# Three orderings in a four-layer kernel: four row buffers instead of six in the routed experts, and earlier merge steps and another place for the square roots in the gated delta rule

## The chip, the cores and the metric

The kernel runs as one program on one core of a Trainium2 chip. A core has TensorE (PE in the profile; its weight loads are PEld), VectorE (DVE), ScalarE (ACT), GpSimd (POOL) and SyncE (SP), which here issues nearly all DMAs. Each engine works through its own list of instructions in order and waits on semaphores that others raise. The metric is the device time of one execution in microseconds, less is better. Three runs of the kernel before took 4772.33, 4773.20 and 4778.78 us, median 4773.2 us.

## The reference

Two transformer-like layers on 2048 tokens of width 256, each a mixer and a feed-forward part, all with a layer norm before and after and a residual. The first mixer is softmax attention with 16 heads. The first feed-forward part is a mixture of experts, of which each token takes two of 16:

```
topk_w, topk_idx = jax.lax.top_k(softmax(x @ gate_w.T), 2)
gu = jnp.einsum('th,ehj->etj', x, w_gate_up); h = silu(g) * u
y = jnp.einsum('eti,eih,te->th', h, w_down, combine) + _swiglu(x @ shared_gate_up, SI) @ shared_down
```

The second mixer is a gated delta rule with 16 key heads and 32 value heads of 128; a causal convolution of 4 taps and SiLU make q, k, v from the projections, and for each token

```
state = state * exp(g_t);  kv_mem = k_t @ state
delta = (v_t - kv_mem) * b_t;  state = state + k_t x delta;  out_t = q_t @ state
core = norm_w * (out * rsqrt(mean(out * out) + EPS)) * silu(z);  y = core @ w_out
```

The last part is a feed-forward network with weights stored as integers. All of it is float32.

## The kernel before, in words

The phases follow one another. Two of them matter here.

**The routed experts (moe_phase).** The rows of the tokens are scattered by expert into a DRAM array, `rows_dram`, of 47 tiles of 128 rows. First 32 shared units are computed, then the 47 routed tiles. SP loads tile i with `rows_in(i)` into one of 6 buffers, `xg`, and stores its result with `rows_out(i)`. Its loop is `rows_in(i)`, then `rows_out(i - 6)`, so a store always stands six or more tiles behind the load. A DMA on SP's list waits for a semaphore with everything behind it waiting too. TensorE runs a software pipeline: in the pass of unit u it does `turn_x(u + 1)` (transposes the rows of the next tile, and waits for their landing), `up(u)`, `turn_h(u - 1)` and `down(u - 2)`. ScalarE does `copy_x(u + 1)`, SiLU of u and `copy_y(u - 2)`, which raises `y_copied`, what `rows_out` waits for.

**The delta rule (delta_heads).** Tokens are worked in chunks of 128. Four chunks of one key head (with its 2 value heads) make a quad; there are 64 quads. A loop over periods works on four quads at once: n is projected and convolved (front), n - 1 prepared (prep), n - 2 has its 32x32 inverses merged into 128x128 ones (merge), n - 3 runs through the recurrence (rec), one chunk in every 4 of the 16 slots. A table of slots sets the order on TensorE, VectorE and ScalarE; no scheduler moves anything.

The inverses of the diagonal 32x32 blocks are solved by GpSimd, row by row (`solve_row`, two dependent operations for each row, 31 rows). The blocks travel through DRAM: VectorE writes `lm` (`lower`), SP sends it out and back in as `blocks_l` (`blocks_out`), GpSimd starts at its landing (25 rows in this period, `FIRST_ROWS`, and 6 in the next, `LAST_ROWS`, then `flush_blocks`), SP sends the result to `xs_dram` and back as `inverse_t` (`blocks_in`), and TensorE merges. In a period SP's order is `blocks_in(merge)`, then `blocks_out(prep)`.

The merge of a quad is five steps on TensorE: `turn_blocks` (waits for `inverse_t` and for `vr_done`, since `scale_v` of the prepared quad must have read the same PSUM banks), `merge32_left`, `merge32_right`, `merge64_left`, `merge64_right`. Between them ScalarE (`copy_blocks`) and VectorE (`merged32_left` and the others) copy the results out of PSUM.

GpSimd has three other small tasks in each period: `gates`, `norm`, and four times `root(g)`, the power -1/2 of a 128x2 tile. `root(g)` waits for ScalarE's mean square of chunk g (`osc_in`); VectorE's `gate(g)` waits for the root, and it stands on VectorE's list at stage 1 of the next chunk; TensorE's `turn_gated(g)` follows at stage 2.

Of the kernel before, what the change touches and what calls it, by code (L numbers as in the profile page):

```python
# [602 lines left out]
def moe_phase(c, normed, a):  # L603
# [10 lines left out]
    AHEAD = 6  # L614
    with ExitStack() as ctx:
# [27 lines left out]
        xg = [f(f"x_rows{i}", [P, D]) for i in range(AHEAD)]  # L643
# [15 lines left out]
        x_in = [c.sem(ctx, f"moe_x_in{i}") for i in range(AHEAD)]  # L659
# [18 lines left out]
        def _(sp):  # L678
# [55 lines left out]
        def _(pe):  # L734
            def turn_x(u):
                i = u - N_S
                pe.wait_ge(x_in[i % AHEAD], 16 * (i // AHEAD + 1))
                if i >= 2:
                    pe.wait_ge(s["x_copied"], i - 1)
                for k in range(KD):  # L740
                    last = pe.transpose(xt_ps[i % 2][:, k * P:(k + 1) * P], xg[i % AHEAD][:, k * P:(k + 1) * P], c.ident[:, :])
                last.then_inc(s["x_turned"], 1)
# [323 lines left out]

ROOT_ROWS = (28, 18)
# [128 lines left out]
def delta_heads(c, tab, a):  # L1196
# [4 lines left out]
    with ExitStack() as ctx:  # L1201
# [127 lines left out]
        def _(pe):  # L1329
# [172 lines left out]
            for n in PERIODS:  # L1502
                front, prep, merge, rec = quads_of(n)
                for slot in range(SLOTS):
# [24 lines left out]
                    if merge is not None:  # L1529
                        if slot == 8:  # L1530
                            turn_blocks(n, merge)
                        if slot == 10:
                            merge32_left(merge)
                        if slot == 12:
                            merge32_right(merge)
                        if slot in (12, 13):
                            project_z(n, merge, slot - 12)
                        if slot == 14:
                            merge64_left(merge)
                        if slot == 15:  # L1540
                            merge64_right(merge)

        @block.scalar
        def _(act):
# [81 lines left out]
            for n in PERIODS:  # L1626
                front, prep, merge, rec = quads_of(n)
                for slot in range(SLOTS):
# [12 lines left out]
                    if merge is not None and slot == 9:  # L1641
                        copy_blocks(merge)
# [18 lines left out]
        def _(pool):  # L1661
# [45 lines left out]
            for n in PERIODS:  # L1707
                front, prep, merge, rec = quads_of(n)
                if merge is not None:
                    for i in LAST_ROWS:  # L1710
                        solve_row(i)
                    flush_blocks()
                if front is not None:
                    gates(front)
                if prep is not None:
                    norm(prep)
                if rec is not None:
                    root(QC * rec)
                if prep is not None:
                    start_blocks(prep)  # L1720
                for i in FIRST_ROWS:
                    if rec is not None and i in ROOT_ROWS:
                        root(QC * rec + 1 + ROOT_ROWS.index(i))
                    if prep is not None:
                        solve_row(i)
                if rec is not None:
                    root(QC * rec + 3)

        @block.vector
        def _(dve):  # L1730
# [136 lines left out]
            for n in PERIODS:  # L1867
                front, prep, merge, rec = quads_of(n)
                for slot in range(SLOTS):
# [153 lines left out]
```

## Time and profile before

| | |
|---|---|
| three runs, median | 4773.2 us (4772.33 to 4778.78) |
| profiled execution, its own time | 4772.33 us |
| its span in the trace | 4770.4 us |
| routed tiles, TensorE from the first `turn_x` to the last product | about 1312 to 1451 us |
| delta rule, first to last start of a block solve | 1631.22 to 4421.60 us, 64 solves |
| TensorE busy | 3945.3 us, 83% |
| VectorE, ScalarE, GpSimd busy | 3026.3, 2231.8, 2010.8 us |

Line numbers (L1667) are those of the kernel before. In the change they are one lower in the experts and three lower in the delta rule. The busy time of TensorE is that of pipelined matmuls with modelled ends, so full busyness doesn't mean peak. The granted clock (PEclk) is 1.00 at TensorE's full clock and 0.50 at half.

### The profile page before, as it was taken

The numbers are of one execution on the slowest core, as the hardware profiler recorded it, in microseconds if no ns is written. First come the engines' busy times: TensorE is split into PE (matmuls) and PEld (weight loads), VectorE is DVE, ScalarE is ACT, GpSimd is POOL, SyncE is SP. The second block draws the span as 40 slices with busy tenths as digits, with TensorE's granted clock in tenths as the row PEclk, the third lists the DMA queues.
The fourth block names the chain that finished last, engine by engine and source line by source line (L and its number), as shares of the span: only waits on it lengthen the run. The fifth ranks groups of instructions, "written<-read, shape, count | busy, mean of one in ns | idle before, by whom it ended". The sixth has DMA issues, their size and how long they took to land. (4 is left out here: it accounts for less than half of the span.)

```text
span 4770.4 us, 71547 instructions
## 1 busy us (share of the span) xinstructions
PE 3945.3 (83%) x23438; PEld 2510.8 (53%) x23438; DVE 3026.3 (63%) x7155; ACT 2231.8 (47%) x5604; POOL 2010.8 (42%) x4629
## 2 busy tenths in 40 slices
PE   3579999995892588888888988988888888889576
PEld 2323333222551366666666666666666666666444
DVE  4268888862324467677776776776766767767522
ACT  2436666671131345555554554555554555455210
POOL 0000000000203276676676666666667667667200
PEclk7769999995896689999998999999998999999888
DMA  0000000000521101111111111111111111110000
GB/s 27 0 0 1 1 1 1 1 1 3 188 86 48 30 18 33 24 27 32 24 28 30 24 29 30 24 32 26 24 33 26 24 33 26 24 33 18 10 28 18
DMA packets 256235, 127.21 MB, mean 27 GB/s; under 512 B 218514, under 2 KB 240915, under 8 KB 252948
## 3 DMA queue, kind: packets, MB, share of 16 engines
q1 hardware_dynamic: 252820, 114.50, 9.4%
q0 software_dynamic: 3072, 8.39, 0.5%
q8 instruction: 184, 3.01, 0.3%
q14 instruction: 159, 1.30, 0.1%
HBM read 87.22 MB, written 35.39 MB: 26 GB/s over the span
## 5 line engine op out<-in xcount | busy, mean ns | idle before, releaser
L1667 POOL TENSOR_TENSOR dl_blocks_tmp<-dl_blocks_l,dl_blocks_x 128x60 f32<-128x60 f32 (+24 forms) x1984 | 700.2, 353 | 739.1 <-DMA dl_blocks_l<-lm_dram 603.3
L1672 POOL TENSOR_TENSOR dl_blocks_x<-dl_blocks_x,dl_blocks_tmp 128x60 f32<-128x60 f32 (+24 forms) x1984 | 720.8, 363 | 155.4
L550 DVE TENSOR_REDUCE part_max<-mx 128x1 f32<-128x512 f32 x1024 | 636.6, 682 | 80.6 <-PE mx L412 80.5
L1833 DVE SCALAR_TENSOR_TENSOR dl_conv<-dl_raw,dl_weights,dl_conv 128x512 f32<-128x512 f32 x768 | 581.2, 783 | 60.1 <-ACT dl_conv L1601 55.6
L486 ACT ACTIVATE normed_t<-sc 128x1024 f32<-128x1024 f32 x512 | 496.3, 1021 | 221.2 <-PE sc L423 220.9
L1390 PE MATMUL prep<-normed_t,dl_weights 128*128 128x512 f32 x1024 | 536.1, 651 | 17.6 <-DMA dl_weights<-in_w_delta 17.2
L1550 ACT ACTIVATE dl_q_state<-rec_a,t_neg_decay 128x128 f32<-128x128 f32 x512 | 160.5, 364 | 522.4 <-DVE dl_r L1736 522.4
L412 PE MATMUL mx<-k_t,q_t 96*128 96x512 bf16 x1024 | 374.1, 400 | 11.0 <-DVE part_max L550 9.1
L1497 PE MATMUL gate_y_ps<-dl_weights,dl_gated_t 128*128 128x256 f32 x1024 | 322.3, 442 | 34.3 <-ACT dl_gated_t L1556 34.3
L1767 DVE SCALAR_TENSOR_TENSOR dl_gated<-dl_core,dl_out_scale,dl_z_gate 128x128 f32<-128x128 f32 x512 | 174.6, 381 | 256.0 <-POOL dl_out_scale L1705 255.9
L1736 DVE SCALAR_TENSOR_TENSOR dl_r<-rec_a,t_neg_decay,dl_v_scaled 128x128 f32<-128x128 f32 x512 | 155.7, 345 | 243.6 <-PE rec_a L1461 242.9
L423 PE MATMUL sc<-q_t,k_t 99*128 99x512 bf16 x1024 | 304.6, 380 | 0.6
L1390 PEld LDWEIGHTS prep<-normed_t,dl_weights 128*128 128x128 f32 x1024 | 209.2, 214 | 182.2 <-issue 168.2
L395 POOL COPY v_staged<-v 128x256 f32<-128x256 f32 x16 | 6.4, 402 | 703.3 <-PE o_ps L435 703.3
L1600 ACT ACTIVATE dl_raw<-prep 128x512 f32<-128x512 f32 x256 | 153.2, 598 | 316.1 <-PE prep L1390 316.1
L435 PE MATMUL o_ps<-normed_t,v_staged 128*32 128x512 f32 x2048 | 272.8, 605 | 0.4 <-ACT normed_t L486 0.4
L1556 ACT ACTIVATE dl_gated_t<-gate_y_ps 128x256 f32<-128x256 f32 x256 | 99.0, 387 | 354.0 <-PE gate_y_ps L1489 353.7
L1489 PE MATMUL gate_y_ps<-ident,dl_gated 128*128 128x128 f32 x512 | 105.5, 289 | 182.9 <-DVE dl_gated L1767 181.3
L1497 PEld LDWEIGHTS gate_y_ps<-dl_weights,dl_gated_t 128*128 128x128 f32 x1024 | 197.9, 210 | 98.6 <-ACT dl_gated_t L1556 71.1
L1404 PE MATMUL prep<-dl_weights,normed_t 128*128 128x256 f32 x1024 | 248.6, 386 | 0.0
L412 PEld LDWEIGHTS mx<-k_t,q_t 96*128 96x128 bf16 x1024 | 82.6, 97 | 310.2 <-DVE part_max L550 253.8
L1562 ACT ACTIVATE dl_junk<-dl_core 128x128 bf16<-128x128 f32 x512 | 153.4, 301 | 196.9 <-DVE dl_core L1759 196.5
(279 smaller groups left out, 8327.2 us busy)
## 6 DMA issues: line engine op xcount, KB each, us to landing
dl_blocks_l<-lm_dram SPq DMA_DIRECT2D x256, 128.0 KB, 2.6
dl_weights<-in_w_delta SPq DMA_DIRECT2D x16, 1032.0 KB, 5.3
lm_dram<-dl_lm SPq DMA_DIRECT2D x256, 32.0 KB, 1.6
xs_dram<-dl_blocks_x SPq DMA_DIRECT2D x256, 32.0 KB, 2.0
dl_inverse_t<-xs_dram SPq DMA_DIRECT2D x256, 32.0 KB, 1.9
rows_dram<-moe_y_rows SPq DMA_DIRECT2D x1, 6016.0 KB, 22.6
moe_x_rows<-rows_dram SPq DMA_DIRECT2D x47, 128.0 KB, 2.2
back_dram<-moe_y_rows SPq DMA_DIRECT2D x47, 128.0 KB, 1.7
```

What stands on the lines that cost most here:

```text
L412: pe.matmul(bank_of(x)[:, :], QT[0:SPLIT_ROWS, i, qt * P:(qt + 1) * P], KT[0:SPLIT_ROWS, i, b * 512:(b + 1) * 512], start=True, stop=True) ...
L423: last = pe.matmul(sc[u][:, b, :], KT[0:SCORE_ROWS, h, kt * P:(kt + 1) * P], QT[0:SCORE_ROWS, h, (2 * u + b) * BQ:(2 * u + b + 1) * BQ], s ...
L435: last = pe.matmul(o_ps[32 * qb:32 * qb + 32, :], vs[h % 2][:, kt, :], probs[:, kt % 2, qb * BQ:(qb + 1) * BQ], start=(kt == 0), stop=(kt ...
L486: act.activation(probs[:, e % 2, u * 2 * BQ:(u + 1) * 2 * BQ], flat(sc[u][:, :, :]), ACT.Exp, scale=float(DH) ** -0.5).then_inc(s["exp_don ...
L550: dve.reduce_max(part_max[:, t % NT, x[2]:x[2] + 1], bank_of(x)[:, :], AX.X).then_inc(s["ring_read"], 1)
L1390: last = pe.matmul(flat(bank[:, :, :]), proj_w(kh, k, m, 1), x_cols(k, q, 0, QT_), start=(k == 0), stop=(k == KD - 1))
L1404: last = pe.matmul(flat(PB[1 + u][:, 2 * j:2 * j + 2, :]), x_cols(k, q, (2 * u + j) * P, P), proj_w(kh, k, CH, VH), start=(k == 0), stop=( ...
L1497: last = pe.matmul(gy[:, 1, :], gt[g % 2][:, h, :], w_out(kh)[:, h, :], start=(h == 0), stop=(h == VH - 1))
L1667: pool.tensor_tensor(out, L[:, 0:i, i].unsqueeze(1).broadcast_to([P, NM - c0, i]), Xs[:, c0:NM, i:i + 1].broadcast_to([P, NM - c0, i]), AL ...
L1672: pool.tensor_tensor(Xs[:, c0:NM, 0:i], Xs[:, c0:NM, 0:i], out, ALU.add).then_inc(s["solve_step"], 1)
L1767: last = dve.scalar_tensor_tensor(gated[g % 2][:, h, :], on[g % 2][:, h, :], osc[g % 2][:, h:h + 1], zn_[r % 2][:, ch, h, :], ALU.mult, AL ...
L1833: dve.scalar_tensor_tensor(cv[:, m, :], raw[:, m, k:k + QT_], tap(kh, m, k), cv[:, m, :], ALU.mult, ALU.add).then_inc(s["conv_step"], 1)
```

## The change

Three edits, with nothing computed differently.

1. The routed experts have 4 row buffers instead of 6. `rows_in(i)` waits for `x_turned` of tile i - 4 instead of i - 6, and SP's loop is `rows_in(i)`, `rows_out(i - 3)`.
2. The merge steps on TensorE stand two slots earlier: `turn_blocks` in slot 6 (before 8), `merge32_left` 8 (10), `merge32_right` 10 (12), `merge64_left` 12 (14), `merge64_right` 14 (15). ScalarE's `copy_blocks` stands in slot 7 (9). On VectorE `merged32_left` is in slot 9 (11), `merged32_right` in 11 (13), `merged64_left` in 13 (15), and `merged64_right` stays in 15.
3. GpSimd's order around the solve: before, `gates`, `norm`, `root` of chunk 0, start of the blocks, and the roots of chunks 1 and 2 ahead of rows 28 and 18. Now `root` of chunk 0, `norm`, `gates`, `root` of chunk 1, start of the blocks, and `root` of chunk 2 ahead of row 19. The root of chunk 3 stays behind the first rows.

```
-    AHEAD = 6
-                if i >= AHEAD:
-                    sp.wait_ge(s["x_turned"], i - AHEAD + 1)
-                sp.dma_start(xg[i % AHEAD][:, :], ...).then_inc(x_in[i % AHEAD], 16)
+                if i >= 4:
+                    sp.wait_ge(s["x_turned"], i - 3)
+                sp.dma_start(xg[i % 4][:, :], ...).then_inc(x_in[i % 4], 16)
-            for i in range(ROUTED_TILES + AHEAD):
+            for i in range(ROUTED_TILES + 3):
                 if i < ROUTED_TILES:
                     rows_in(i)
-                if i >= AHEAD:
-                    rows_out(i - AHEAD)
+                if i >= 3:
+                    rows_out(i - 3)
...
                     if merge is not None:
+                        if slot == 6:
+                            turn_blocks(n, merge)
                         if slot == 8:
-                            turn_blocks(n, merge)
+                            merge32_left(merge)
                         if slot == 10:
-                            merge32_left(merge)
+                            merge32_right(merge)
                         if slot == 12:
-                            merge32_right(merge)
+                            merge64_left(merge)
                         if slot in (12, 13):
                             project_z(n, merge, slot - 12)
                         if slot == 14:
-                            merge64_left(merge)
-                        if slot == 15:
                             merge64_right(merge)
...
-                if front is not None:
-                    gates(front)
-                if prep is not None:
-                    norm(prep)
                 if rec is not None:
                     root(QC * rec)
                 if prep is not None:
+                    norm(prep)
+                if front is not None:
+                    gates(front)
+                if rec is not None:
+                    root(QC * rec + 1)
+                if prep is not None:
                     start_blocks(prep)
-                for i in FIRST_ROWS:
-                    if rec is not None and i in ROOT_ROWS:
-                        root(QC * rec + 1 + ROOT_ROWS.index(i))
-                    if prep is not None:
+                    for i in FIRST_ROWS:
+                        if rec is not None and i == 19:
+                            root(QC * rec + 2)
                         solve_row(i)
```

What this does to three lists of instructions:

SP where the first rows of the routed tiles are loaded (`moe_x_rows0` to `5` are the row buffers, `moe_y_rows` those of the results), before:

```order
L692 DMA moe_x_rows4<-rows_dram 128x256
L692 DMA moe_x_rows5<-rows_dram 128x256
L692 DMA moe_x_rows0<-rows_dram 128x256 [waits moe_x_turned]
L696 DMA back_dram<-moe_y_rows0 128x256 [waits moe_y_copied]
L692 DMA moe_x_rows1<-rows_dram 128x256 [waits moe_x_turned]
```

and now:

```order
L691 DMA moe_x_rows2<-rows_dram 128x256
L691 DMA moe_x_rows3<-rows_dram 128x256
L695 DMA back_dram<-moe_y_rows0 128x256 [waits moe_y_copied]
L691 DMA moe_x_rows0<-rows_dram 128x256 [waits moe_x_turned]
L695 DMA back_dram<-moe_y_rows1 128x256 [waits moe_y_copied]
L691 DMA moe_x_rows1<-rows_dram 128x256 [waits moe_x_turned]
```

Before, seven loads stand ahead of the store of tile 0; now four do. The load of tile k stood behind the store of tile k - 7, and stands behind that of tile k - 4.

GpSimd from the flush of one solve to the first rows of the next (`dl_out_scale` is a root, `dl_norm_k` is `norm`, `dl_g_upto` is `gates`), before:

```order
L1685 TENSOR_SCALAR dl_blocks_x<-dl_blocks_x 128x256 [waits dn_solve_step]
L1700 TENSOR_TENSOR dl_g_upto<-t_g,t_upto 128x1024 [waits dn_d_mm]
L1692 TENSOR_TENSOR dl_norm_k<-dl_nsq,t_half 128x4 [waits dn_vr_done,dn_scal]
L1705 TENSOR_TENSOR dl_out_scale<-dl_out_scale,t_mhalf 128x2 [waits dn_osc_in]
L1679 COPY dl_blocks_x<-t_unit 128x256 [waits dn_x_out]
L1667 TENSOR_TENSOR dl_blocks_tmp<-dl_blocks_l,dl_blocks_x 128x31 [waits dn_l_in,dn_solve_step]
```

and now:

```order
L1682 TENSOR_SCALAR dl_blocks_x<-dl_blocks_x 128x256 [waits dn_solve_step]
L1702 TENSOR_TENSOR dl_out_scale<-dl_out_scale,t_mhalf 128x2 [waits dn_osc_in]
L1689 TENSOR_TENSOR dl_norm_k<-dl_nsq,t_half 128x4 [waits dn_vr_done,dn_scal]
L1697 TENSOR_TENSOR dl_g_upto<-t_g,t_upto 128x1024 [waits dn_d_mm]
L1702 TENSOR_TENSOR dl_out_scale<-dl_out_scale,t_mhalf 128x2 [waits dn_osc_in]
L1676 COPY dl_blocks_x<-t_unit 128x256 [waits dn_x_out]
L1664 TENSOR_TENSOR dl_blocks_tmp<-dl_blocks_l,dl_blocks_x 128x31 [waits dn_l_in,dn_solve_step]
```

A second root now stands ahead of the wait for the blocks (`dn_l_in`), and one fewer behind it.

TensorE in slots 6 to 8 of a period (`gate_y_ps<-ident` is `turn_gated`, `merge_ps<-ident,dl_inverse_t` is `turn_blocks`, `gate_y_ps<-dl_weights` is `project_out`, `rec_a<-dl_state` opens a chunk), before:

```order
L1489 MATMUL gate_y_ps<-ident,dl_gated 128x128 [waits dn_y_added,dn_gated_done]
L1489 MATMUL gate_y_ps<-ident,dl_gated 128x128
L1497 MATMUL gate_y_ps<-dl_weights,dl_gated_t 128x256 [waits dn_w_scaled,dn_gt_copied]
L1497 MATMUL gate_y_ps<-dl_weights,dl_gated_t 128x256
L1390 MATMUL prep<-normed_t,dl_weights 128x512 [waits dn_attn_done,dn_landed1]
L1390 MATMUL prep<-normed_t,dl_weights 128x512
L1460 MATMUL rec_a<-dl_state,dl_kq 128x256 [waits dn_state_done]
L1461 MATMUL rec_a<-dl_state,dl_kq 128x256
L1416 MATMUL merge_ps<-ident,dl_inverse_t 128x128 [waits dn_merge_out,dn_vr_done,dn_y_in]
```

and now:

```order
L1486 MATMUL gate_y_ps<-ident,dl_gated 128x128 [waits dn_y_added,dn_gated_done]
L1486 MATMUL gate_y_ps<-ident,dl_gated 128x128
L1413 MATMUL merge_ps<-ident,dl_inverse_t 128x128 [waits dn_merge_out,dn_vr_done,dn_y_in]
L1413 MATMUL merge_ps<-ident,dl_inverse_t 128x128 x3
L1413 MATMUL merge_ps<-ident,dl_inverse_t 128x128 [waits dn_merge_out,dn_vr_done]
L1413 MATMUL merge_ps<-ident,dl_inverse_t 128x128 x3
L1494 MATMUL gate_y_ps<-dl_weights,dl_gated_t 128x256 [waits dn_w_scaled,dn_gt_copied]
```

The transposes with their waits for `vr_done` and `y_in` have moved from behind the first products of the third chunk to ahead of `project_out` in slot 7.

## Rows read from the trace of the kernel before

**Rows 1.** Waits, whole span: engine, line, waited for: us, times, longest.
```profile
POOL dl_blocks_tmp L1667 <- DMA dl_blocks_l<-lm_dram: 603.3, 64, 11.3
```

**Rows 2.** Windows: busy us of PE, PEld, DVE, ACT, POOL (instructions), clock, DMA.
```profile
140.00:300.00 160.00, 90.32 (x476) 58.94 (x476) 47.71 (x133) 80.80 (x143) 3.79 (x10) 0.73 0.00 0
1320.00:1440.00 120.00, 120.00 (x509) 71.69 (x509) 30.93 (x128) 45.44 (x128) 0.00 (x0) 1.00 0.31 90
3022.00:3023.00 1.00, 1.00 (x3) 0.82 (x4) 0.63 (x1) 0.00 (x0) 0.76 (x4) 0.50 0.00 0
```

**Rows 3.** Timeline of one routed tile: start us, us, engine, line, operation.
```profile
1360.11 0.44 PE L741 MATMUL moe_xt_ps<-ident,moe_x_rows 128*128 128x128 f32 x2
...
1362.94 0.44 PE L741 MATMUL moe_xt_ps<-ident,moe_x_rows 128*128 128x128 f32 x2
1363.05 0.38 ACT L838 ACTIVATE moe_y_rows<-moe_y_ps 128x256 f32<-128x256 f32 x1 [0.96 <-PE moe_y_ps L783]
...
1363.82 0.43 SPq L692 DMA_DIRECT2D moe_x_rows<-rows_dram  x1
```

**Rows 4.** The tile view of `moe_x_rows`: its landings.
```profile
DMA to landing us min/median/max: 2.0/2.2/4.0
```

**Rows 5.** Timeline of TensorE, `up` of shared units at half and at full clock.
```profile
1233.47 2.55 PE L752 MATMUL moe_gu_ps<-moe_w_gate_up,normed_t 128*128 128x352 f32 x4
...
1237.48 1.45 PE L752 MATMUL moe_gu_ps<-moe_w_gate_up,normed_t 128*128 128x352 f32 x4
```

**Rows 6.** Timeline of GpSimd: the first solve's start, one period, the last start.
```profile
1631.22 0.36 POOL L1667 TENSOR_TENSOR dl_blocks_tmp<-dl_blocks_l,dl_blocks_x 128x31 f32<-128x31 f32 x1 [8.32 <-DMA dl_blocks_l<-lm_dram]
...
3002.11 0.71 POOL L1705 TENSOR_TENSOR dl_out_scale<-dl_out_scale,t_mhalf 128x2 f32<-128x2 f32 x1
...
3003.43 0.30 POOL L1667 TENSOR_TENSOR dl_blocks_tmp<-dl_blocks_l,dl_blocks_x 128x54 f32<-128x54 f32 x1
3003.82 0.63 POOL L1672 TENSOR_TENSOR dl_blocks_x<-dl_blocks_x,dl_blocks_tmp 128x54 f32<-128x54 f32 x1
...
3024.83 0.71 POOL L1705 TENSOR_TENSOR dl_out_scale<-dl_out_scale,t_mhalf 128x2 f32<-128x2 f32 x1
...
3029.60 1.08 POOL L1685 TENSOR_SCALAR dl_blocks_x<-dl_blocks_x 128x256 f32<-128x256 f32 x1
...
3044.01 0.25 POOL L1667 TENSOR_TENSOR dl_blocks_tmp<-dl_blocks_l,dl_blocks_x 128x31 f32<-128x31 f32 x1 [8.80 <-DMA dl_blocks_l<-lm_dram]
...
4421.60 0.25 POOL L1667 TENSOR_TENSOR dl_blocks_tmp<-dl_blocks_l,dl_blocks_x 128x31 f32<-128x31 f32 x1 [9.41 <-DMA dl_blocks_l<-lm_dram]
```

**Rows 7.** Timeline of SP in two periods: start, us of the issues.
```profile
2855.69 1.81 SPq L1313 DMA_DIRECT2D dl_inverse_t<-xs_dram  x4
2858.51 1.78 SPq L1292 DMA_DIRECT2D lm_dram<-dl_lm  x4
...
3034.60 1.81 SPq L1313 DMA_DIRECT2D dl_inverse_t<-xs_dram  x4
3036.51 1.95 SPq L1292 DMA_DIRECT2D lm_dram<-dl_lm  x4
```

**Rows 8.** Timeline of VectorE and ScalarE in the same period.
```profile
3003.43 1.56 DVE L1833 SCALAR_TENSOR_TENSOR dl_conv<-dl_raw,dl_weights,dl_conv 128x512 f32<-128x512 f32 x2
3035.28 1.11 DVE L1815 SCALAR_TENSOR_TENSOR dl_lm<-dl_attn,dl_s,prep 128x128 f32<-128x128 f32 x4
3038.36 1.27 DVE L1802 TENSOR_TENSOR dl_v_scaled<-merge_ps,dl_norm_k 128x512 f32<-128x512 f32 x2
3038.60 0.29 ACT L1566 ACTIVATE dl_out_scale<-dl_meansq,dl_q_eps 128x2 f32<-128x2 f32 x1
```

**Rows 9.** Timeline of TensorE: the stops of the same period.
```profile
3020.67 1.24 PE L1451 MATMUL merge_ps<-dl_inverse,dl_merge 64*64 64x64 f32 x16 [1.66 <-DVE dl_merge L1837]
...
3036.38 0.38 PE L1489 MATMUL gate_y_ps<-ident,dl_gated 128*128 128x128 f32 x2
...
3047.43 0.44 PE L1489 MATMUL gate_y_ps<-ident,dl_gated 128*128 128x128 f32 x2 [2.44 <-DVE dl_gated L1767]
```

More of the change, by code:

```diff
@@ L642, in moe_phase @@
         expert_at = f("tile_expert_at", [1, ROUTED_TILES], I32)
-        xg = [f(f"x_rows{i}", [P, D]) for i in range(AHEAD)]
+        xg = [f(f"x_rows{i}", [P, D]) for i in range(4)]
         xt = [f(f"x_t{i}", [P, KD, P]) for i in range(2)]
@@ L658, in moe_phase @@
         s = {n: c.sem(ctx, "moe_" + n) for n in names}
-        x_in = [c.sem(ctx, f"moe_x_in{i}") for i in range(AHEAD)]
+        x_in = [c.sem(ctx, f"moe_x_in{i}") for i in range(4)]
         y_out = [c.sem(ctx, f"moe_y_out{i}") for i in range(4)]
@@ L689, in rows_in @@
             def rows_in(i):
-                if i >= AHEAD:
-                    sp.wait_ge(s["x_turned"], i - AHEAD + 1)
-                sp.dma_start(xg[i % AHEAD][:, :], a["rows_dram"][i * P:(i + 1) * P, :]).then_inc(x_in[i % AHEAD], 16)
+                if i >= 4:
+                    sp.wait_ge(s["x_turned"], i - 3)
+                sp.dma_start(xg[i % 4][:, :], a["rows_dram"][i * P:(i + 1) * P, :]).then_inc(x_in[i % 4], 16)
             def rows_out(i):
@@ L736, in turn_x @@
                 i = u - N_S
-                pe.wait_ge(x_in[i % AHEAD], 16 * (i // AHEAD + 1))
+                pe.wait_ge(x_in[i % 4], 16 * (i // 4 + 1))
                 if i >= 2:
@@ L740, in turn_x @@
                 for k in range(KD):
-                    last = pe.transpose(xt_ps[i % 2][:, k * P:(k + 1) * P], xg[i % AHEAD][:, k * P:(k + 1) * P], c.ident[:, :])
+                    last = pe.transpose(xt_ps[i % 2][:, k * P:(k + 1) * P], xg[i % 4][:, k * P:(k + 1) * P], c.ident[:, :])
                 last.then_inc(s["x_turned"], 1)
@@ L1065 @@
 LAST_ROWS = range(6, 0, -1)
-ROOT_ROWS = (28, 18)
 SOLVE_STEPS = 2 + 2 * (BLK - 1)
@@ L1640, in _ @@
                             exponents(prep, slot - 2)
-                    if merge is not None and slot == 9:
+                    if merge is not None and slot == 7:
                         copy_blocks(merge)
@@ L1719, in _ @@
                 if prep is not None:
+                    norm(prep)
[4 more added lines that the diff above has]
+                if prep is not None:
                     start_blocks(prep)
-                for i in FIRST_ROWS:
-                    if rec is not None and i in ROOT_ROWS:
-                        root(QC * rec + 1 + ROOT_ROWS.index(i))
-                    if prep is not None:
+                    for i in FIRST_ROWS:
+                        if rec is not None and i == 19:
+                            root(QC * rec + 2)
                         solve_row(i)
+                elif rec is not None:
+                    root(QC * rec + 2)
                 if rec is not None:
@@ L1898, in _ @@
                     if merge is not None:
+                        if slot == 9:
+                            merged32_left(merge)
                         if slot == 11:
-                            merged32_left(merge)
+                            merged32_right(merge)
                         if slot == 13:
-                            merged32_right(merge)
-                        if slot == 15:
                             merged64_left(merge)
```

## The prediction

> **What bounds the kernel now.** I read the page first, then the waits, then the timelines of all engines over one routed tile and one period of the delta rule; the reader should look in each for the engine that never waits, or waits only for its own past.
>
> In the routed tiles that is TensorE: between 1320 and 1440 us it is busy 120.00 of 120.00 us at clock 1.00 [rows 2]. A tile takes 1362.94 - 1360.11 = 2.83 us from one `turn_x` to the next [rows 3]. SP's load of rows is hidden: seven are issued ahead of the first store.
>
> In the delta rule GpSimd's largest wait is the landing of the blocks: 603.3 us in 64 waits [rows 1]. The 63 periods between the first start, 1631.22, and the last, 4421.60, are 44.29 us each [rows 6]. The period shown is a ring through GpSimd, SP and DMA alone: the solve ends at 3029.60 + 1.08 = 3030.68, SP sends the result out and issues `inverse_t` until 3034.60 + 1.81 = 3036.41, sends `lm` at 3036.51, and GpSimd restarts at 3044.01 [rows 6, 7]. VectorE had `lm` ready at 3035.28 + 1.11 = 3036.39 [rows 8], so its chain ties with SP. In 19 of the 63 periods SP waits for it: the period at 2855.69 shows `lm` sent 1.01 us after SP was free instead of 0.10 [rows 7]. TensorE has stops in the period: 2.44 us for VectorE's gate, which waits for the root behind the block landing, and 1.66 us for a merge copy [rows 9]; the clock right behind the latter is 0.50 [rows 2].
>
> **Edit 1, the row buffers.** The load of tile k now stands on SP directly behind the store of tile k - 4. That store waits for `copy_y(k - 4)`, which follows `down(k - 4)`, the last thing TensorE does ahead of `turn_x(k)`. So the load can't be issued before TensorE is at the point of needing it. For k = 4 to 46, 43 tiles, TensorE waits for a whole trip. From `turn_x` to the issue of the load behind the store: 1363.82 - 1360.11 = 3.71 us [rows 3]; from there to landing 2.2 us [rows 4]; with 0.1 us for the semaphore (my allowance) a tile takes 6.0 us instead of 2.83, were the clock to stay full.
>
> It won't stay full. TensorE would be busy 2.83 of 6.0 us, 47%. The stage at 140 to 300 us has TensorE busy 90.32 of 160 us, 56%, at a mean clock of 0.73 [rows 2]. At 0.73 the 2.83 us become 3.88, 1.05 more: 7.0 us for a tile. Edit 1 costs 43 x (7.0 - 2.83) = 179 us. Bounds: full clock and the fastest landing, 43 x (3.71 + 2.0 - 2.83) = 124 us. All at half clock: `up` takes 2.55 us instead of 1.45 [rows 5], 1.76 times; 2.83 x 0.76 = 2.2 more for the tile, so 43 x (6.0 + 2.2 - 2.83) = 231 us. I take 7.0, from the stage whose busy share is nearest.
>
> The Trainium skill (TensorE: Matmul & The Clock Gate, HAM oscillation) says that a loop whose products are shorter than its wait for a transfer starts every pass on the throttled clock. By that rule the tiles would lie at the 8.2 us end; whether it holds throughout is a rival below. No row here shows this loop with such a stop.
>
> **Edit 3, the roots.** Three roots lie inside the ring before, two after. The one taken out, at 3002.11, took 0.71 us [rows 6]. It goes to where GpSimd is idle: ScalarE has its input at 3038.60 + 0.29 = 3038.89 [rows 8], the root ends near 3039.6, and the landing is at 3044.01 [rows 6], 4.4 us later, room for the short copy between too. If that cover went, the root would cost the same 0.7 again. `gates` moves 1.9 us later and is needed a period later. 63 x 0.7 = 44 us gained. The bound above is 1.0 us for the root, what one took under a convolution: 63 us; below, nothing.
>
> VectorE's gate of chunk 1 no longer waits behind the landing, so the 2.44 us stop of TensorE goes, and with the merge steps further apart (edit 2) the 1.66 us stop goes too. These are off the ring except in the 19 periods in which VectorE's `lm` is late: 19 x 0.91 = 17 us gained if it is in time from now on.
>
> **Edit 2, the merge.** `turn_blocks` in slot 6 must wait for `vr_done`, at 3038.36 + 1.27 = 3039.63, and for `inverse_t`, issued until 3036.41 (landing about 3038). TensorE is there at 3036.38 + 0.3 [rows 9]. So it stops for some 2.3 us to the first transposes and 2.9 to the last, and at half clock behind that: about 4.5 us in all, against 4.1 us of stops and half-clock stretches behind them that are removed. TensorE's list without stops is about 36 us of the 44, so I expect it to run ahead of GpSimd again and to wait once more, for the root of chunk 3: that stands at 3024.83 in the ring, 5 us ahead of the solve's end [rows 6], and TensorE will be there some 2 us early. From that root to `lm` the way was 3036.39 - 3025.54 = 10.9 us with 1 us of slack in it; with half-clock products it comes out even with SP's 3036.41. So I expect a ring bound by GpSimd and SP, with `lm` late now and then.
>
> One thing is given back. GpSimd's operations take about twice as long under a convolution on VectorE: 0.63 us for a 128x54 one at 3003.82, against 0.30 for its neighbour at 3003.43 [rows 6, 8]. Before, one of the 12 convolutions fell into GpSimd's idle time; with slot 8 later on TensorE it falls into the solve: 0.33 x 63 = 21 us lost.
>
> Delta rule: -44 - 17 + 21 = -40 us. Bounds: -80 (root at 1.0, `lm` never late, nothing given back), and +20 (`lm` late by 0.9 us in all 63 periods, 40 more than before: -44 + 40 + 21 = +17).
>
> **Sum.** The profiled execution took 4772.33 us, 1.9 beyond its span, and 0.9 below the median of the runs. 4772.3 + 179 - 40 = 4911 us, 4912 against the median.
>
> **Rivals.**
> - *The clock stays low in all routed tiles*, as the skill's rule has it. For it: 3.1 us of idleness in each tile, more than the 1.66 us behind which the clock was 0.50 [rows 2, 9]. Against: at half clock TensorE is busy 5.0 of 8.2 us, 61%, more than in the stage with 0.73. Time: 4772 + 231 - 40 = 4963.
> - *The clock stays full there.* For it: the gap is regular and the work between is dense. Against: rows 2. Time: 4772 + 43 x (6.0 - 2.83) - 40 = 4868.
> - *The merge stop becomes the ring's bound.* Place: TensorE in slot 6, waiting for `vr_done`. Price: with 2.9 us there, 2 us at the root of chunk 3 and half clock behind both, the path from the root to `lm` grows by up to 1.7 us beyond SP; 63 x 1.6 = 100, less 40. It decides if the granted clock falls behind both stops in every period. Time: about 4772 + 179 + 60 = 5011.
> - *The rows arrive in time, and only the delta rule changes:* faster. Four buffers would suffice if the load of tile k stood one store further ahead, or if `copy_y(k - 4)` ended 2.6 us ahead of `turn_x(k)`. Place: SP behind the store; it decides from a load issued 2.3 us before TensorE comes to it. For it: the whole load is only 2.2 us. Against: the order of SP's list, and `copy_y` starting 0.11 us after the next `turn_x` [rows 3]. Time: 4772 - 40 = 4732.
>
> **How the numbers follow.** Forecast 0.58; clock all low 0.14; clock full 0.14; merge bound 0.10; rows in time 0.04. The range 4840 to 4985 holds the forecast, both cases of the clock, and leaves out the last two. Runs of this kernel can tell 0.2%, 9.5 us. Only the last case is faster: 0.04. To come out within 9.5 us the rows would have to arrive in time with no gain in the delta rule: 0.01. Slower: 0.95.
>
> **What the profile after would show.** Step by step: TensorE waiting for `moe_x_rows` 43 times, some 3 us each, a tile every 7 us, clock near 0.75 in this stage, and the stage about 180 us longer. In the delta rule: no wait of the gate of chunk 1 for its root; TensorE waiting in slot 6 for `inverse_t` or for `v_scaled`; a period of 43.7 us; GpSimd's solve, from landing to flush, some 0.4 us shorter. I am wrong if the tiles stay at 2.8 us, or if the period of the delta rule is above 44.3.

## The result, and the profile after

The changed kernel took 5020.4 us (median of 4 runs, 5009.3 to 5026.08), against 4774.24 us (4 runs) of the kernel before beside it: a ratio of 1.0511, 95% interval 1.0491 to 1.0532, 246 us slower. The forecast was 4912 with a range up to 4985: the direction was right, the size too small, and the time lies outside the range.

The profiled execution took 5005.56 us (span 5003.6), 233 us more than that of before, so it shows nearly all of the difference. I read it in the order in which I had read the one before. First the routed tiles: the summary of TensorE's transposes of rows (duration min/median/max in ns, then first and last start), the landings of the rows, and TensorE's waits (total us, times, longest).

```profile
L740 PE MATMUL moe_xt_ps<-ident,moe_x_rows x94: 272/421/477, 1312.5 to 1661.8; 128*128 128x128 f32 x94
...
DMA to landing us min/median/max: 2.1/2.2/2.4
...
PEld moe_xt_ps L740 <- DMA moe_x_rows<-rows_dram: 151.6, 43, 3.8
PE moe_xt_ps L740 <- DMA moe_x_rows<-rows_dram: 129.9, 43, 3.2
```

The 43 waits are there, 3.0 us each. The timeline of one tile (start us, us, engine, line, operation, in brackets the idle time before it and what ended it):

```profile
1407.07 0.69 PE L740 MATMUL moe_xt_ps<-ident,moe_x_rows 128*128 128x128 f32 x2 [2.97 <-DMA moe_x_rows<-rows_dram]
1407.56 2.55 PE L759 MATMUL moe_gu_ps<-moe_w_gate_up,moe_x_t 128*128 x4
1412.08 0.38 ACT L837 ACTIVATE moe_y_rows<-moe_y_ps 128x256 f32<-128x256 f32 x1 [1.62 <-PE moe_y_ps L782]
1412.49 0.32 SPq L695 DMA_DIRECT2D back_dram<-moe_y_rows  x1
1412.85 0.43 SPq L691 DMA_DIRECT2D moe_x_rows<-rows_dram  x1
1415.09 0.69 PE L740 MATMUL moe_xt_ps<-ident,moe_x_rows 128*128 128x128 f32 x2 [3.05 <-DMA moe_x_rows<-rows_dram]
```

This is the chain of the prediction: copy of the result, store, load, landing, `turn_x`. A tile takes 1415.09 - 1407.07 = 8.02 us instead of 2.83 [rows 3]. The trip from issue to landing is 2.24 us, as forecast; what is longer is the way from `turn_x` to the issue: 1412.85 - 1407.07 = 5.78 us instead of 3.71. TensorE's products are longer: `up` takes 2.55 us, its half-clock length [rows 5]. The windows (us; busy us of PE, PEld, DVE, ACT and POOL; granted clock, DMA share, GB/s) of the whole stretch, of one tile's work, of the wait behind it, and of the wait ahead of it:

```profile
1320.00:1600.00 280.00, 174.24 (x430) 96.53 (x429) 26.23 (x108) 38.90 (x108) 0.00 (x0) 0.64 0.11 33
1407.10:1412.00 4.90, 4.90 (x12) 2.71 (x12) 0.73 (x3) 0.70 (x2) 0.00 (x0) 0.56 0.00 0
1412.10:1415.00 2.90, 0.00 (x0) 0.00 (x0) 0.00 (x0) 0.36 (x1) 0.00 (x0) 0.97 0.32 90
1404.20:1407.00 2.80, 0.00 (x0) 0.00 (x0) 0.00 (x0) 0.32 (x1) 0.00 (x0) 0.50 0.30 94
```

The mean clock of the stretch is 0.64, but in this tile the products ran at 0.56, and most of the full clock was granted while TensorE stood still. Over the whole stretch the trace gives 0.57 for the time in which TensorE was busy and 0.76 for the time in which it was idle, and in each of the 43 tiles that wait, `turn_x` starts at 0.50.

Then the delta rule. Its largest waits, its first, one middle and its last start of a solve with the roots of one period, and SP's issues:

```profile
POOL dl_out_scale L1702 <- ACT dl_out_scale L1563: 340.8, 74, 12.0
POOL dl_blocks_tmp L1664 <- DMA dl_blocks_l<-lm_dram: 293.5, 64, 9.8
PE gate_y_ps L1486 <- DVE dl_gated L1767: 144.7, 64, 8.0
PE merge_ps L1413 <- DMA dl_inverse_t<-xs_dram: 131.0, 35, 21.1
PE merge_ps L1413 <- issue: 88.7, 29, 3.2
...
1854.72 0.25 POOL L1664 TENSOR_TENSOR dl_blocks_tmp<-dl_blocks_l,dl_blocks_x 128x31 f32<-128x31 f32 x1 [9.61 <-DMA dl_blocks_l<-lm_dram]
...
4603.62 0.70 POOL L1702 TENSOR_TENSOR dl_out_scale<-dl_out_scale,t_mhalf 128x2 f32<-128x2 f32 x1 [6.11 <-ACT dl_out_scale L1563]
4608.10 0.25 POOL L1664 TENSOR_TENSOR dl_blocks_tmp<-dl_blocks_l,dl_blocks_x 128x31 f32<-128x31 f32 x1 [3.43 <-DMA dl_blocks_l<-lm_dram]
4618.85 0.75 POOL L1702 TENSOR_TENSOR dl_out_scale<-dl_out_scale,t_mhalf 128x2 f32<-128x2 f32 x1 [0.37 <-ACT dl_out_scale L1563]
4632.79 0.71 POOL L1702 TENSOR_TENSOR dl_out_scale<-dl_out_scale,t_mhalf 128x2 f32<-128x2 f32 x1
4637.41 1.12 POOL L1682 TENSOR_SCALAR dl_blocks_x<-dl_blocks_x 128x256 f32<-128x256 f32 x1
4651.85 0.25 POOL L1664 TENSOR_TENSOR dl_blocks_tmp<-dl_blocks_l,dl_blocks_x 128x31 f32<-128x31 f32 x1 [5.23 <-DMA dl_blocks_l<-lm_dram]
...
4597.80 1.80 SPq L1310 DMA_DIRECT2D dl_inverse_t<-xs_dram  x4
4601.07 1.78 SPq L1289 DMA_DIRECT2D lm_dram<-dl_lm  x4
```

GpSimd's wait for the blocks [rows 1] has halved, 603.3 to 293.5 us, but the period is no shorter: the idle time now stands ahead of the root that was moved, 340.8 us. The first solve starts 1854.72 - 1631.22 = 223.5 us later than before [rows 6]: that is edit 1. From there to the last start it takes 2797.13 us, 63 periods of 44.40, against 44.29 [rows 6]: 7 us more where I forecast 40 less. SP's last two rows show `lm` sent 1.47 us after `inverse_t` was issued instead of 0.10, the lateness of [rows 7], which should have gone.

### The profile page after: what moved, and what is told of

The parts are those of the page before. It is cut to its first block and busy times, and to the rows that moved or that the text cites. A ratio compares the mean times of both kernels' runs of the same rounds, so it can differ in the third digit from the quotient of the medians.

```text
span 5003.6 us, 71485 instructions
## 1 busy us (share of the span) xinstructions
PE 4020.0 (80%) x23438; PEld 2524.0 (50%) x23438; DVE 3040.1 (61%) x7155; ACT 2235.9 (45%) x5604; POOL 2045.4 (41%) x4629
## 5 line engine op out<-in xcount | busy, mean ns | idle before, releaser
L1664 POOL TENSOR_TENSOR dl_blocks_tmp<-dl_blocks_l,dl_blocks_x 128x60 f32<-128x60 f32 (+24 forms) x1984 | 730.0, 368 | 434.2 <-DMA dl_blocks_l<-lm_dram 293.5
L1387 PE MATMUL prep<-normed_t,dl_weights 128*128 128x512 f32 x1024 | 514.2, 628 | 18.1 <-DMA dl_weights<-in_w_delta 17.3
L1494 PE MATMUL gate_y_ps<-dl_weights,dl_gated_t 128*128 128x256 f32 x1024 | 340.3, 464 | 2.8 <-ACT dl_gated_t L1553 2.8
L1702 POOL TENSOR_TENSOR dl_out_scale<-dl_out_scale,t_mhalf 128x2 f32<-128x2 f32 x256 | 190.6, 745 | 355.2 <-ACT dl_out_scale L1563 340.8
L1767 DVE SCALAR_TENSOR_TENSOR dl_gated<-dl_core,dl_out_scale,dl_z_gate 128x128 f32<-128x128 f32 x512 | 206.2, 442 | 167.8 <-POOL dl_out_scale L1702 167.7
L1413 PE MATMUL merge_ps<-ident,dl_inverse_t 128*128 128x128 f32 x512 | 111.7, 384 | 219.8 <-DMA dl_inverse_t<-xs_dram 131.0
L924 DVE TENSOR_TENSOR moe_hidden<-moe_silu,moe_gu_ps 128x176 f32<-128x176 f32 x79 | 26.6, 338 | 380.2 <-ACT moe_silu L847 380.2
L1494 PEld LDWEIGHTS gate_y_ps<-dl_weights,dl_gated_t 128*128 128x128 f32 x1024 | 221.0, 233 | 64.5 <-ACT dl_gated_t L1553 18.7
```

The costliest lines, as they stand in the source:

```text
L1387: last = pe.matmul(flat(bank[:, :, :]), proj_w(kh, k, m, 1), x_cols(k, q, 0, QT_), start=(k == 0), stop=(k == KD - 1))
L1494: last = pe.matmul(gy[:, 1, :], gt[g % 2][:, h, :], w_out(kh)[:, h, :], start=(h == 0), stop=(h == VH - 1))
L1664: pool.tensor_tensor(out, L[:, 0:i, i].unsqueeze(1).broadcast_to([P, NM - c0, i]), Xs[:, c0:NM, i:i + 1].broadcast_to([P, NM - c0, i]), AL ...
L1767: last = dve.scalar_tensor_tensor(gated[g % 2][:, h, :], on[g % 2][:, h, :], osc[g % 2][:, h:h + 1], zn_[r % 2][:, ch, h, :], ALU.mult, AL ...
```

## The experiments

Medians of 4 to 7 runs; the kernel before ran on the same chip in each comparison. "Edit 1" are the row buffers, "edit 2" the merge steps, "edit 3" the roots.

**Each edit alone.** The kernel before with one of the edits, line for line as in the change.

*Edit 1 alone.*

> The kernel before with the row buffers and SP's order of the change alone (4 buffers, store lag 3). Theory (loads behind stores, and a falling clock, carry the whole loss): 43 tiles wait about 3 us each, a tile takes 8.0 to 8.4 us, the stage is 223 to 240 us longer, time about 5010, the period of the delta rule unchanged at 44.3. Rival (the delta rule carries a part of the 246 us of the medians that the one profile doesn't show): less, 4990 or below.

4992.84 us (4988.81 to 4995.49), ratio 1.0465 [1.0450, 1.0479]: 222 us lost. That is 17 us under the 5010 expected: a tile takes 7.9 us in the mean, not 8.0 to 8.4. The delta rule is untouched, 44.24 us a period. Edit 1 alone costs nine tenths of what the change costs.

*Edit 2 alone.*

> The kernel before with the earlier merge steps alone; roots stay ahead of rows 28 and 18. Theory (the early transposes stop TensorE in slot 6 and the stop for the root of chunk 1 remains): slower, period 44.3 to 45, time +10 to +40, about 4795. Rival (a merge step is off the ring, GpSimd and SP set the period): no change, 4774.

4785.46 us (4778.27 to 4791.99), ratio 1.0032 [1.0019, 1.0044]: 15 us lost, in the range expected. The solve is 0.44 us longer.

*Edit 3 alone.*

> The kernel before with the new places of the roots alone. Theory of the prediction: one root of 0.7 us less in the ring in 63 periods, and no stop for chunk 1: 30 to 44 us faster, about 4735. Rival (GpSimd's solve gets as much slower through VectorE's work in it as it saves by the root): sum of the 64 solves unchanged at 30.4 us each, time 4774.

4690.5 us (4687.14 to 4695.20), ratio 0.9833 [0.9820, 0.9847]: 80 us gained, where I expected 30 to 44, and the fastest kernel of the study that leaves no work out.

*Edits 2 and 3.*

> Merge and roots of the change, row buffers as before. Theory (from the two traces: period 44.40 instead of 44.29): +7 us, 4781, the solve 30.4 us. Rival (interaction with the clock after the long stops, so that the medians differ more than the profiles): +20 or more.

4782.52 us (4779.60 to 4793.47), ratio 1.0031 [1.0020, 1.0042]: 12 us lost. If the two added up, it would be -80 + 15 = -65; they don't, by 77 us. So edit 2, which costs 15 alone, costs 92 beside edit 3. The miss in the delta rule is here.

**Edit 1: number of buffers or order on SP?** Six buffers, with the store loop of the change:

```
-            for i in range(ROUTED_TILES + AHEAD):
+            for i in range(ROUTED_TILES + 3):
...
-                if i >= AHEAD:
-                    rows_out(i - AHEAD)
+                if i >= 3:
+                    rows_out(i - 3)
```

> Six row buffers, with the order of the change on SP (store of tile i - 3 behind the load of tile i). Theory (order alone): the same as the change of the buffers alone, about 4993. Rival (buffers): near 4775.

4998.87 us (4998.35 to 5000.07), ratio 1.0470 [1.0453, 1.0488]: the whole loss with all six buffers. And four buffers, with the store one tile later (`AHEAD = 4`, nothing else):

> The kernel before with 4 row buffers, but with its own loop on SP (rows_out(i - 4)): the load of tile k stands behind the store of tile k - 5, one tile further ahead. Theory (SP's order makes the loss, not the number of buffers): the trip of 6.0 us is spread over two tiles, 3.0 to 3.1 us for a tile, +8 to +15 us, about 4783. Rival (four buffers are too few in any order): a tile at 5 us or more, above 4850.

4793.39 us (4785.37 to 4797.25), ratio 1.0037 [1.0022, 1.0051]: 19 us lost of 222. The rows of TensorE and SP show that in these tiles a load is issued 2.24 us ahead of the `turn_x` that needs it, as long as a trip takes:

```profile
1381.27 0.43 SPq L692 DMA_DIRECT2D moe_x_rows<-rows_dram  x1
1383.51 0.44 PE L741 MATMUL moe_xt_ps<-ident,moe_x_rows 128*128 128x128 f32 x2
1384.39 0.43 SPq L692 DMA_DIRECT2D moe_x_rows<-rows_dram  x1
1386.63 0.44 PE L741 MATMUL moe_xt_ps<-ident,moe_x_rows 128*128 128x128 f32 x2 [0.20 <-DMA moe_x_rows<-rows_dram]
```

The four buffers cost nearly nothing; that the load stands behind the store of the tile just computed costs nearly all.

**Edit 1: the trip or the clock?** Edit 1 with filler products into an unused half of a PSUM tile ahead of TensorE's wait for the rows of tiles 4 to 46, so that TensorE is busy while it waits. First nine fillers:

```
                 i = u - N_S
+                for _ in range(9 if i >= 4 else 0):
+                    pe.matmul(xt_ps[i % 2][:, D:2 * D], c.ident[:, :], c.XT[:, 0, 0:D], start=True, stop=True)
                 pe.wait_ge(x_in[i % 4], 16 * (i // 4 + 1))
```

> The buffers of the change alone, and 9 extra matmuls of 128x256 into unread PSUM columns on TensorE ahead of each wait for the rows, about 2.6 us at full clock: they fill the stop and add no wait of their own. Theory (some 2 of the 5.2 us that a tile gained are the clock's): clock 1.00 in the stage, a tile at 6.0 us, stage +137 us, about 4910. Rival (the trip itself is longer than 3.7 + 2.3 us and the clock costs little): still 8 us a tile, 4993.

4946.57 us (4942.77 to 4951.63), ratio 1.0361 [1.0344, 1.0379]. The clock is 1.00, but the fillers take 3.9 us and end behind the landing: a tile takes 6.8 us and TensorE doesn't wait. So the 4910 expected was missed, and this gives only a bound: the clock costs at least 1.2 us a tile. With six fillers (in the code each is a product of 128x256, as the nine were):

> The kernel before with edit 1 alone, and six filler products (128x128 transposes of a constant into an unused half of a PSUM tile; nothing of the output comes from them) ahead of TensorE's wait for the rows of tiles 4 to 46. Nine of them took 3.9 us a tile, held the clock at 1.00 and overshot the landing (tile 6.8 us). Six are some 2.6 us. If the clock is what edit 1 costs beyond the trip (theory): fillers end just ahead of the landing, the clock stays at 1.00, TensorE still waits some 0.5 us a tile, a tile takes 6.0 us, the term of the trip in my sum, and the kernel 4770 + 43 x (6.0 - 2.83) = 4907 us, 86 us faster than edit 1 alone at 4993. If the trip itself was mis-sized (rival), the tile stays above 6.8 us with a wait above 1.3 us and the kernel at 4943 or more.

4907.18 us (4904.57 to 4910.19), ratio 1.0283 [1.0265, 1.0300], where 4907 was expected. The window of the stretch and two tiles:

```profile
1320.00:1600.00 280.00, 257.25 (x1078) 174.66 (x1076) 34.16 (x141) 50.31 (x139) 8.58 (x9) 0.98 0.15 47
...
1400.22 0.44 PE L742 MATMUL moe_xt_ps<-ident,moe_x_rows 128*128 128x128 f32 x2 [0.24 <-DMA moe_x_rows<-rows_dram]
1403.96 0.43 SPq L691 DMA_DIRECT2D moe_x_rows<-rows_dram  x1
1406.11 0.44 PE L742 MATMUL moe_xt_ps<-ident,moe_x_rows 128*128 128x128 f32 x2 [0.17 <-DMA moe_x_rows<-rows_dram]
```

At full clock the load is issued 3.74 us behind `turn_x` and lands 2.15 us later: 5.9 us a tile. TensorE did more work than with edit 1 alone, and the kernel is 86 us faster, or 89 if each is taken against the kernel before beside it (222 and 133 us lost): the half clock that came with the idle time costs 2.0 to 2.1 us in each of 43 tiles.

**Edits 2 and 3: which merge step is it?** Edit 3, with `turn_blocks` and `copy_blocks` in slots 6 and 7 and all later merge steps where they were:

```
-                        if slot == 8:
+                        if slot == 6:
                             turn_blocks(n, merge)
...
-                    if merge is not None and slot == 9:
+                    if merge is not None and slot == 7:
                         copy_blocks
```

> Roots of the change, row buffers as before, and of the merge only the transposes and ScalarE's copies two slots earlier (slots 6 and 7); the other merge steps where they were. Theory (the stop alone carries the loss): as with all merge steps moved, 4770 to 4795. Rival (the other steps' places carry it): 4700 or less.

4740.88 us (4735.11 to 4744.54), ratio 0.9926 [0.9913, 0.9940]. Neither expectation was met: the time lies between them, 50 us above edit 3 alone, or 43 if each is taken against the kernel before beside it. So the early transposes alone give back about half of the 92 us, and the places of the other merge steps the rest. And edit 3 with every merge step one slot earlier (`turn_blocks` in 7, `copy_blocks` in 8, the others on TensorE in 9, 11, 13 and 15, on VectorE in 10, 12 and 14):

> Roots of the change, row buffers as before, and the whole merge one slot earlier than before (transposes at the end of slot 7, the rest in 9, 11, 13 and 15, copies between) instead of two. Theory (the stop in slot 6 costs, since it delays the third chunk and the convolutions into GpSimd's solve): no stop in slot 7, so like the roots alone or faster, 4675 to 4695. Rival (earlier merge work itself crowds VectorE and TensorE): between 4690 and 4783.

4758.02 us (4740.19 to 4765.88), ratio 0.9964 [0.9950, 0.9977]. My theory of 4675 to 4695 failed, and the time lies in the range of the rival. TensorE's stop at the transposes is gone, 0.4 us in the mean of the periods instead of 3.3 in edits 2 and 3, and the solve stays short, 29.23 us, but `lm` is late in 46 of 63 periods.

**What makes the solve longer?** The solve goes from the first row to the end of the flush. From the timelines of GpSimd, SP and VectorE I worked out, as means over the 63 periods, the solve, the time from the end of SP's last issue of `inverse_t` to its sending of `lm` (0.10 is no lateness), and the time for which VectorE's convolutions, and all its work, lie inside the solve (these over the periods from 1980 to 4300 us). All in us:

| kernel | period | solve | SP to `lm` | convolutions inside | VectorE inside |
|---|---|---|---|---|---|
| before | 44.29 | 30.39 | 0.38 | 8.5 | 21.9 |
| edit 2 | 44.38 | 30.83 | 0.16 | 9.2 | 24.6 |
| edit 3 | 42.98 | 29.37 | 0.27 | 7.5 | 20.5 |
| edits 2 and 3 | 44.32 | 30.33 | 0.65 | 9.2 | 24.5 |
| after | 44.40 | 30.40 | 0.51 | 9.1 | 24.7 |
| edit 3, transposes in slot 6 | 43.64 | 30.09 | 0.25 | 9.2 | 24.4 |
| edit 3, merge one slot earlier | 43.68 | 29.23 | 1.07 | 8.2 | 21.6 |

The rest of a period, which is the period less the solve and less SP's time to `lm`, is 13.52 us before and 13.3 to 13.5 in the others.

Two things make up what edit 2 costs beside edit 3. The early transposes alone lengthen the solve by 0.72 us (29.37 to 30.09) and leave `lm` as it was, 0.25. The other merge steps, moved too, add 0.24 us to the solve and 0.40 us of lateness (0.25 to 0.65). With the merge one slot earlier only the lateness is there.

The solve goes with VectorE's work inside it. A possible reason is seen in a timeline of edit 3 alone, VectorE's convolution and GpSimd's rows beside and behind it:

```profile
4214.48 1.46 DVE L1836 SCALAR_TENSOR_TENSOR dl_conv<-dl_raw,dl_weights,dl_conv 128x512 f32<-128x512 f32 x2
...
4214.37 0.24 POOL L1672 TENSOR_TENSOR dl_blocks_x<-dl_blocks_x,dl_blocks_tmp 128x28 f32<-128x28 f32 x1
4214.69 0.70 POOL L1667 TENSOR_TENSOR dl_blocks_tmp<-dl_blocks_l,dl_blocks_x 128x54 f32<-128x54 f32 x1
4215.47 0.63 POOL L1672 TENSOR_TENSOR dl_blocks_x<-dl_blocks_x,dl_blocks_tmp 128x54 f32<-128x54 f32 x1
4216.17 0.30 POOL L1667 TENSOR_TENSOR dl_blocks_tmp<-dl_blocks_l,dl_blocks_x 128x52 f32<-128x52 f32 x1
```

Two convolutions, two operations of GpSimd of 0.63 and 0.70 us, and 0.30 us for the one that starts when they are over. To test it I shortened the convolutions and nothing else, to 16 of 512 columns, in edit 3 alone and in edits 2 and 3 together:

```
-                dve.scalar_tensor_tensor(cv[:, m, :], raw[:, m, k:k + QT_], tap(kh, m, k), cv[:, m, :],
+                dve.scalar_tensor_tensor(cv[:, m, 0:16], raw[:, m, k:k + 16], tap(kh, m, k), cv[:, m, 0:16],
```

> Roots of the change alone, and VectorE's convolution taps work on 16 of 512 columns (the rest of the convolution is left out); orders and semaphores stay. Theory (GpSimd's solve is lengthened by VectorE's convolutions beside it): the solve shrinks from 29.4 to about 26 to 27 us, time 4450 to 4560. Rival (it is not contention): solve stays 29.4.

> Merge and roots of the change, row buffers as before, with the same short convolutions. Theory (the earlier merge costs by pushing convolutions into the solve): the solve within 0.3 us of that of the roots with short convolutions, where with whole convolutions it is 1.0 us longer. Rival (other work of VectorE or the order on GpSimd lengthens it): still 1.0 us longer.

Edit 3: 4500.60 us (4497.95 to 4504.19), ratio 0.9421 [0.9406, 0.9435]. Edits 2 and 3: 4486.26 us (4484.60 to 4492.65), ratio 0.9393 [0.9379, 0.9408]. With short convolutions the earlier merge costs nothing, if anything it gains 14 us; with full ones it costs 92. Both rivals fell: the solve is 25.77 us in edit 3 with short convolutions, a little under the 26 to 27 expected, and 25.98 in edits 2 and 3, 0.21 us longer, where with whole convolutions it is 0.96 longer. The lateness of `lm` changed as well, 0.84 us in the first and 0.22 in the second, so the times alone don't show the cause; the solves do. The page's groups of the solve's two operations (count, then total us and mean ns of one), of edit 3, of edits 2 and 3, of edit 3 with short convolutions, and of edits 2 and 3 with short convolutions, one fence for each:

```profile
L1667 POOL TENSOR_TENSOR dl_blocks_tmp<-dl_blocks_l,dl_blocks_x 128x60 f32<-128x60 f32 (+24 forms) x1984 | 724.6, 365 | 427.4 <-DMA dl_blocks_l<-lm_dram 286.7
L1672 POOL TENSOR_TENSOR dl_blocks_x<-dl_blocks_x,dl_blocks_tmp 128x60 f32<-128x60 f32 (+24 forms) x1984 | 686.1, 346 | 155.4
```

```profile
L1667 POOL TENSOR_TENSOR dl_blocks_tmp<-dl_blocks_l,dl_blocks_x 128x60 f32<-128x60 f32 (+24 forms) x1984 | 730.5, 368 | 433.8 <-DMA dl_blocks_l<-lm_dram 293.1
L1672 POOL TENSOR_TENSOR dl_blocks_x<-dl_blocks_x,dl_blocks_tmp 128x60 f32<-128x60 f32 (+24 forms) x1984 | 725.7, 366 | 155.4
```

```profile
L1667 POOL TENSOR_TENSOR dl_blocks_tmp<-dl_blocks_l,dl_blocks_x 128x60 f32<-128x60 f32 (+24 forms) x1984 | 597.3, 301 | 425.0 <-DMA dl_blocks_l<-lm_dram 284.4
L1672 POOL TENSOR_TENSOR dl_blocks_x<-dl_blocks_x,dl_blocks_tmp 128x60 f32<-128x60 f32 (+24 forms) x1984 | 583.8, 294 | 155.4
```

```profile
L1667 POOL TENSOR_TENSOR dl_blocks_tmp<-dl_blocks_l,dl_blocks_x 128x60 f32<-128x60 f32 (+24 forms) x1984 | 602.8, 304 | 444.2 <-DMA dl_blocks_l<-lm_dram 303.5
L1672 POOL TENSOR_TENSOR dl_blocks_x<-dl_blocks_x,dl_blocks_tmp 128x60 f32<-128x60 f32 (+24 forms) x1984 | 591.8, 298 | 155.5
```

The same instructions in the same number: the earlier merge lengthens them by 45.5 us with whole convolutions and by 13.5 with short ones, and short convolutions shorten them by 229.6 us, 0.30 us for each of the 768 convolutions. The merge itself has no instruction on GpSimd. It reaches the solve mostly through TensorE, which stands at the transposes in slot 6 for about 3 us in a period: 3.3 us in the mean in edits 2 and 3, 3.0 with the transposes alone in slot 6, and 0.4 with them in slot 7, where the solve stays short. TensorE's two longest stops in a period of edits 2 and 3 are shown first, for the gate of chunk 3 and in slot 6, and behind them the two longest in a period of edit 3 alone:

```profile
4361.67 0.69 PE L1489 MATMUL gate_y_ps<-ident,dl_gated 128*128 128x128 f32 x2 [3.87 <-DVE dl_gated L1770]
...
4376.01 1.21 PE L1416 MATMUL merge_ps<-ident,dl_inverse_t 128*128 128x128 f32 x8 [2.56 <-issue]
```

```profile
4224.02 0.44 PE L1489 MATMUL gate_y_ps<-ident,dl_gated 128*128 128x128 f32 x2 [1.52 <-DVE dl_gated L1770]
4225.25 1.50 PE L1444 MATMUL merge_ps<-dl_inverse_t,dl_lm 64*64 64x64 f32 x16 [0.79 <-DVE dl_inverse L1840]
```

By the order of TensorE's list the third chunk and the convolutions that follow it start later behind the stop in slot 6, and they move from GpSimd's idle time into its solve. In the middle periods of the traces 2.2 of the twelve convolutions touch GpSimd's idle time in edit 3, 1.0 before and fewer than 0.1 in edits 2 and 3. What makes `lm` late when the other merge steps stand earlier was not tried.

## Why the prediction was right or wrong

**Edit 1, the mechanism: right.** The load stands behind the store of tile k - 4, 43 waits, a landing 2.2 us after the issue. The chain without the clock was put at 6.0 us; with the clock held up it measured 5.9, and the kernel lost 133 us where the term said 43 x (6.0 - 2.83) = 136. The rival of rows in time has fallen, and the pair of experiments on order and number shows that my condition for it, a load one store further ahead, was the true one: then 19 us are lost, with four buffers. The direction, slower, was right for this reason.

**Edit 1, the clock: this step failed.** I took 1.05 us a tile, from a stage with a mean clock of 0.73 [rows 2]. It measured 8.0 - 5.9 = 2.1 us a tile from the timelines, and 86 / 43 = 2.0 from the times. The bound of all at half clock, 8.2 us a tile and 231 us in all, was within 0.2 us a tile, and edit 1 cost 222. What failed was to take the clock from another stage because its busy share was nearest. In that stage the clock under TensorE's busy time was 0.74, worked out from the trace, much as its mean, so the mean itself priced the products there rightly. In the routed tiles it was 0.57 under the busy time, and 2.83 / 0.57 = 5.0 us of products gives the 2.1 us more. Even their own mean, 0.64, would have given only 1.6, since it also counts the 0.76 of the idle time. Under a wait in each tile, what counts is at which level the products start: 0.50 in all 43. A row had pointed there: behind 1.66 us of idleness [rows 9] the clock was 0.50 [rows 2]. Some 43 us of the miss are this step.

The Trainium skill (TensorE: Matmul & The Clock Gate, HAM oscillation) has it that a loop whose products are shorter than its wait for a transfer starts every pass on the throttled clock. The trace agrees on the start: 2.55 us for `up` in the tiles looked at, and a median of 794 ns for its products over the whole stage, against 459 at full clock. It differs in the condition, which was met in my sum (2.83 us of products, 3.1 of waiting) but not as measured: 5.0 us of products, 3.0 of waiting. I had named that as a rival with a chance of 0.14; it should have been the forecast.

**Edit 3: direction right, mechanism incomplete.** The solve became 1.02 us shorter, not 0.71, and 80 us were gained instead of 44 + 17. The two roots left inside the solve take 1.41 us where three took 2.33, and the two operations of its rows 10 us less in all (1421.0 to 1410.7 us), 0.16 a period. With them 1.4 us less of VectorE's work lie in the solve, 1 us of it convolutions. That this comes from the gate of chunk 1, which no longer waits behind the landing, fits the order but was not tried. I had counted the end of that stop as off the ring. Of the 17 us of lateness 7 came, 0.38 to 0.27 us a period, and the rest of the ring is 0.18 us shorter, 11 us in all, which I had not forecast.

**Edit 2 beside edit 3: this step failed.** The forecast was a gain of 40 us for both, and 12 us were lost. Against a forecast period of 43.65 us it measured 44.32 (edits 2 and 3 alone), and the table says where the 0.67 us are. The solve was to be 30.39 - 0.71 + 0.33 = 30.01 and is 30.33: 20 us in 63 periods. `lm` was to be in time and is late by 0.55 us in the mean: 35 us. The rest of the ring is 0.18 us shorter: -11 us. Together 43 us by the trace, for a miss of 52 by the medians. The one convolution that I charged to the solve is there (8.5 to 9.2 us inside). Some 2 us of VectorE's other operations moved into the solve with it, but they can explain little: with short convolutions the earlier merge put 3.4 us more of VectorE's work inside, and the solve grew by 0.21. The stop of TensorE in slot 6, forecast at 2.3 to 2.9 us, measured 3.0. What fell is that beyond one convolution it and the other merge steps cost nothing on the ring. Of the 92 us that edit 2 costs beside edit 3 the early transposes take 43 to 50, by a longer solve, and the other steps take the rest, mostly by a late `lm`.

**The rival of the merge stop as the ring's bound** is right only in that `lm` became late. In 26 of 63 periods `lm` is late, by up to 1.5 us, near the 1.6 of the rival; I had priced it for every period or none. But it had the cause in the stop of slot 6, and with that stop alone `lm` is no later than in edit 3 (0.25 against 0.27 us). Its total of 5011 us lies close to the measured time, but by a wrong split: it had 179 for edit 1 and 60 for the rest, where the runs gave 222 and 12.

**The range.** It had 231 for edit 1 in its bounds and +20 for the delta rule, 5023 together, and I closed it at 4985, because I gave both a small chance. Both came near these ends: 222 and +12. The direction was no luck, as edit 1's trip carries it, but the two misses, 43 and 52 of the 108 us, added up.

**What stays open.** Edit 1 alone and edits 2 and 3 alone add up to 234 us, the whole change costs 246, with runs between 5009 and 5026 us. Whether the 12 us between are an interaction or scatter was not tried. Open too is what makes `lm` late when the later merge steps stand earlier, and what lengthens the solve beyond the convolutions: the row operations still grow by 13.5 us with short ones.

## What to carry to other kernels

A load that stands on a queue behind the store of the tile just computed is no prefetch, however many buffers there are: count the stores between a load and its use before the buffers. Where a wait is put into a loop of short products, price them at the level of the clock that they start on. A mean clock from another stage does not carry over, and the mean of the stretch itself also counts full clock granted while nothing ran. And a stop on an engine off the ring is free only if the work that it delays does not land beside an operation of the ring that it slows: look at what else runs under the longest one.

## What the runs showed of the hardware

- An idle engine can be shown at full clock: 0.97 between 1412.10 and 1415.00 us with no product running, 0.50 in the wait before. Yet all 43 tiles that waited about 3 us began their products at half clock. Filling the wait with products of no use made the kernel 86 us faster.
- A GpSimd operation beside a VectorE convolution with two inputs in SBUF takes 0.63 to 0.70 us instead of 0.30, and the solve falls from 29.37 to 25.77 us, the delta rule's period from 42.98 to 40.00, when the convolutions are short. The Trainium skill (SBUF — State Buffer, SBUF: two separate sides) says that such a VectorE operation and a GpSimd one that reads SBUF exclude each other for a whole instruction. The trace fits that: while two convolutions of 0.73 us ran, GpSimd got two operations done, each nearly as long as a convolution. It doesn't show which waited for which.
- Moving a root of 0.7 us out of the solve gained 1.3 us a period: 1.0 by the solve, with 1.4 us less of VectorE's work inside it, 0.1 by `lm` and 0.2 by the rest of the ring.
